# Paged attention with a residual chain: GpSimd rotates the new key before it rounds the values

### What does this kernel compute?

```python
q = _rmsnorm(q, q_norm_w)
k = _rmsnorm(k, k_norm_w)
q = _rope(q, pos)
k = _rope(k, pos)
kc = k_cache[block_table].reshape(bsz, L, HK, D)
vc = v_cache[block_table].reshape(bsz, L, HK, D)
k_all = jnp.concatenate([kc, k], axis=1)
v_all = jnp.concatenate([vc, v], axis=1)
...
scores = jnp.einsum('bqhd,bkhd->bhqk', q, k_all) * SCALE
scores = jnp.where(valid[:, None, None, :], scores, -1e+30)
probs = jax.nn.softmax(scores, axis=-1)
o = jnp.einsum('bhqk,bkhd->bqhd', probs, v_all)
o = o.reshape(bsz, seqlen, HQ * D)
return jnp.einsum('bse,de->bsd', o, Wo)
```

### Which lines change?

On GpSimd, the block that splits the values of step n, with its waits, moves from ahead of the key's block to behind it. No instruction, wait or count is added or dropped, and no other engine's order changes.

```diff
-                if is_turn(n, 1):
-                    pool.wait_ge(x2_done, C)
-                if works:
-
-                    if outs:
-                        hold(pool, pool_passed, pv_done, (n - 1) * JT)
-                    hold(pool, pool_passed, kv_in[p], 32 * (n // 2 + 1))
-                    rounded(vH[p][:, KT, :], kv[p][:, 1, :]).then_inc(v_hi, 1)
-                    rounded(vH[p][:, 0:KT, :], v_raw[p][:, :, :]).then_inc(v_hi, 1)
-                    hold(pool, pool_passed, v_hi, (n + 1) * 2)
-                    Gp.tensor_tensor(vL[p][:, KT, :], kv[p][:, 1, :], vH[p][:, KT, :].bitcast(FP32), ALU.subtract)
-                    Gp.tensor_tensor(vL[p][:, 0:KT, :], v_raw[p][:, :, :], vH[p][:, 0:KT, :].bitcast(FP32),
-                                     ALU.subtract).then_inc(v_lo, 1)
                 if begins:
 
                     row = bass.ds(m % B, 1)
...
                     Gp.tensor_scalar(k_rot[:, :], k_u[:, :], k_inv[:, 0:1], 1.0, ALU.mult, ALU.mult
                                      ).then_inc(k_ready, 1)
+                if is_turn(n, 1):
+                    pool.wait_ge(x2_done, C)
+                if works:
...
                 if works:
                     normalise(0)
                     normalise(1)
```

More of the change, by code:

```diff
@@ L366, in turn @@
                                      ).then_inc(k_ready, 1)
+                if is_turn(n, 1):
+                    pool.wait_ge(x2_done, C)
+                if works:
+                    if outs:
+                        hold(pool, pool_passed, pv_done, (n - 1) * JT)
+                    hold(pool, pool_passed, kv_in[p], 32 * (n // 2 + 1))
+                    rounded(vH[p][:, KT, :], kv[p][:, 1, :]).then_inc(v_hi, 1)
+                    rounded(vH[p][:, 0:KT, :], v_raw[p][:, :, :]).then_inc(v_hi, 1)
+                    hold(pool, pool_passed, v_hi, (n + 1) * 2)
+                    Gp.tensor_tensor(vL[p][:, KT, :], kv[p][:, 1, :], vH[p][:, KT, :].bitcast(FP32), ALU.subtract)
+                    Gp.tensor_tensor(vL[p][:, 0:KT, :], v_raw[p][:, :, :], vH[p][:, 0:KT, :].bitcast(FP32),
+                                     ALU.subtract).then_inc(v_lo, 1)
                 if works:
```

### What does the profiler show before the change?

The page is one execution under the profiler, slowest core; times in us unless marked ns, Lnnn a source line. Parts: engine busy times, 40 slices in busy tenths (PEclk is TensorE's granted clock), DMA queues, the critical chain, the costliest instruction groups (busy, mean ns, idle before and its releaser), DMA issues.

```text
span 1224.4 us, 30626 instructions
## 1 busy us (share of the span) xinstructions
PE 1198.3 (98%) x6904; PEld 1035.8 (85%) x6904; DVE 989.8 (81%) x2203; ACT 783.0 (64%) x1638; POOL 833.0 (68%) x1263
## 2 busy tenths in 40 slices
PE   6989999999999999999999999999999999999988
PEld 4768888888888888888888888888888888888877
DVE  7755788888888888888888888888888888888757
ACT  5546666666666666666666666666666666666644
POOL 4217777777777777777777777777777777777640
PEclk9989999999999999999999999999999999999999
DMA  5332233322333323333233332333332333323413
GB/s 197 99 81 67 70 86 86 86 70 80 85 87 85 79 70 86 85 86 86 62 87 85 86 85 67 81 86 85 87 77 72 87 85 86 78 71 82 154 69 138
DMA packets 234856, 106.63 MB, mean 87 GB/s; under 512 B 152657, under 2 KB 218450, under 8 KB 234706
## 3 DMA queue, kind: packets, MB, share of 16 engines
q1 hardware_dynamic: 232960, 104.56, 32.4%
q10 hardware_dynamic: 1874, 1.82, 0.5%
HBM read 104.20 MB, written 35.65 MB: 114 GB/s over the span
## 4 chain that ended last, share of the span: by engine, by line
PE 90%; DVE 2%; ACT 1%; issue 1%; ACTq 0%; DVEq 0%
PE p_o L64 33%; PE scores L64 22%; PE p_q L64 21%; PE turned L757 11%; PE turned L831 2%; DVE scores L592 1%; PE scores L822 1%; DVE ML L546 0%; ACT MH L443 0%; DVE bias L598 0%; PE turned L64 0%; PE scores L782 0%; DVE wL L566 0%; ACT wH L419 0%; ACT prob L450 0%
## 5 line engine op out<-in xcount | busy, mean ns | idle before, releaser
L450 ACT ACTIVATE prob<-scores,bias,q_inv 128x640 f32<-128x640 f32 x256 | 227.1, 887 | 297.5 <-DVE bias L598 297.5
L546 DVE TENSOR_TENSOR ML<-turned,MH 128x512 fp32r<-128x512 f32 x320 | 220.6, 690 | 108.6 <-ACT MH L443 107.0
L592 DVE CUSTOM_DVE_ANT_0 scores<-scores,late 128x640 f32<-128x640 f32 x256 | 211.9, 828 | 42.5 <-PE scores L64 34.1
L330 POOL TENSOR_SCALAR prob<-prob,den_inv 128x640 f32<-128x640 f32 x256 | 206.7, 808 | 15.7 <-DVE den_inv L603 13.0
L443 ACT CAST MH<-turned 128x512 fp32r<-128x512 f32 x320 | 179.3, 583 | 23.6 <-PE turned L757 23.6
L757 PE MATMUL turned<-ident,prob 128*128 128x128 f32 x1280 | 191.5, 272 | 1.0 <-DVE ML L546 1.0
L757 PEld LDWEIGHTS turned<-ident,prob 128*128 128x128 f32 x1280 | 159.0, 140 | 28.0 <-DVE ML L546 1.8
L64 PE MATMUL p_q<-wH,xH 128*128 (+1 forms) x512 | 178.3, 348 | 0.5 <-ACT kv L471 0.5
L64 PE MATMUL p_q<-wH,xL 128*128 (+1 forms) x512 | 173.1, 338 | 0.0
L64 PE MATMUL p_q<-wL,xH 128*128 (+1 forms) x512 | 172.7, 337 | 0.0
L64 PE MATMUL scores<-kH,qH 128*128 128x320 f32 x512 | 169.7, 332 | 1.1 <-DVE qL L546 1.0
(11 more groups left out here) (257 smaller groups left out, 2857.2 us busy)
## 6 DMA issues: line engine op xcount, KB each, us to landing
gathered<-in_kv_cache SPq DMA_DIRECT2D x1024, 32.0 KB, 2.1
wr<-in_wall SPq DMA_DIRECT2D x63, 320.0 KB, 3.3
k_raw<-gathered SPq DMA_DIRECT2D x64, 256.0 KB, 3.1
v_raw<-gathered SPq DMA_DIRECT2D x64, 256.0 KB, 3.9
xTs<-in_mask SPq DMA_DIRECT2D x4, 1024.0 KB, 6.8
rotation<-in_mask SPq DMA_DIRECT2D x4, 1024.0 KB, 5.3
xTs<-in_xT SPq DMA_DIRECT2D x2, 1024.0 KB, 12.2
out<-acc SPq DMA_DIRECT2D x8, 256.0 KB, 2.9
```

The costliest lines, as they stand in the source:

```text
L330: done = Gp.tensor_scalar(prob[p][:, h, :], prob[p][:, h, :], den_inv[p][:, h:h + 1], 1.0, ALU.mult, ALU.mult)
L450: A.activation(prob[p][:, h, :].rearrange("p (a k) -> p a k", a=2), scores[h % 2][:, :, 0:HALF], ACT.Exp, bias=bias[p][:, h:h + 1], scale= ...
L546: return V.tensor_tensor(o, full, high.bitcast(FP32), ALU.subtract)
L592: V.tensor_tensor_reduce(out=s, in0=s, in1=late[:, :, :], scale=1.0, scalar=LOWEST, op0=ALU.subtract, op1=ALU.max, accum_out=row_max[:, h: ...
```

### How fast was the old version?

| | |
|---|---|
| median of the runs | 1225.41 us |
| profiled execution, time | 1226.18 us |
| its span | 1224.4 us |
| mean granted clock of TensorE | 0.997 |
| TensorE busy | 1198.3 us (98%) |
| VectorE busy | 989.8 us (81%) |
| ScalarE busy | 783.0 us (64%) |
| GpSimd busy | 833.0 us (68%) |
| chain that ended last | TensorE 90%, VectorE 2%, ScalarE 1% |

### What happened to the run time?

Change in run time: +10.2%.

The kernel now takes 1351.3 us (1350.01 to 1352.58), 1.1021 times the time before, 95% interval 1.0998 to 1.1043. That is 126 us more, slower by 10%.

The account below looks back on a forecast made before the run. It took TensorE, busy 98%, as the bound, with GpSimd's queries' sum close behind. 61 turns x 2.1 us gave 128 us, less a few us, so about 125 us more: 1350 us, range 1330 to 1364.

Parts of the forecast that it names:

- The rotation cannot start earlier: On GpSimd the new key's rotation waits for ScalarE's square, so the rounding's old place, 2.99 us, becomes idle time.
- The sum of the queries ends 2.1 us later in its turn: On GpSimd, 2.99 us of rounding moved behind the rotation, less 0.87 us idle ahead of the sum, delays that sum.
- 0.87 us of idle time: GpSimd's average wait ahead of the queries' sum, 55.9 us over 64, claimed to absorb part of the moved rounding.
- TensorE waits nearly all of that: At the turning of the new queries TensorE was to lose nearly all of about 2.1 us a turn.
- The turned queries feed the query sums: Claimed chain from turned queries through query sums, inverse, bias and first exponential to the next key's copy and square.
- the loop closes: The chain from queries' sum to next key returns through GpSimd: 16.94 us a turn before, about 19.0 afterwards.
- 61 turns have it whole: Some 61 turns take the full 2.1 us, 128 us; extra TensorE work hides some in the first two.
- The way to end not slower: Key's square arrives about 2 us earlier without GpSimd rounding alongside, leaving 1228 us; within 2% had chance 0.04.
- that account: Follow-up forecasts: work put between rotation and queries' sum, less 0.87 us idle; 1227 us (128 values), 1298 us (512).

### Why was the prediction right?

Main cause: GpSimd's split of the values, 2.77 us a turn, used to run while GpSimd waited for the square of the next key, and now runs between the key's rotation and the sum of the rotated queries. TensorE turns those queries at once and had almost no slack there, so it now loses about 1.74 us at that place in 57 of 64 turns, 1.60 us on average, and the turn grows from 16.97 to 18.95 us. The growth times 63 is 125 of the 126 us. With the large part of the split moved on, behind the last normalising, into another wait, the kernel took 1229.83 us, though the split then ended later than ever; with the whole split behind the rotation but the queries' sum taken forward past the low weights and one head, 1273.81 us, so 77 of the 126 us came back. Most of the 48 us left were then lost at the turning of the probabilities, which waited for the last head's normalising (35.2 us over 61 turns): the queries' sum is not the only thing of GpSimd that TensorE takes with next to no slack.

Point by point:

- The change removes no work and adds none. Right: GpSimd's busy time is 833.0 us before and 839.8 us after, of 1225 and 1348 us. Average load did not decide the time.
- The rotation cannot start earlier, as it waits for the key's square and not for GpSimd. Right: the gap ahead of it grew from 0.45 to 3.25 us in the turn around 606 us, and to 220.3 us in all, before 32.9 us.
- The sum of the queries ends 2.1 us later in its turn, by 2.99 us of split less 0.87 us of idle time. Right in size, 2.11 us in that turn (from the start of the key's part to the end of the queries' sum 11.26 against 9.15 us), but the terms were others. The split took 2.77 us, since its small subtraction no longer runs beside VectorE (0.46 instead of 0.67 us); the idle time took up 0.91 us in that turn, and small differences in the normalising and around it 0.15 us; and the sum itself took 1.69 instead of 1.30 us, as it met a subtraction of VectorE, which was not foreseen. 2.77 - 0.91 - 0.15 + 0.40 = 2.11. On average over the span these two surprises are 0.20 us less (661 to 464 ns) and 0.36 us more (1304 to 1664 ns), and cancel in part. That the step came out at 2.1 us is to this extent luck.
- TensorE waits nearly all of that, and it is not made up. Right in the main: 1.60 us on average at the turning of the queries. Most of the rest of the 1.98 us was lost elsewhere, at the products with the values, where TensorE's weight loads waited 22.9 us for VectorE's low part of the probabilities, before 4.3 us.
- The turned queries feed the query sums, and so the loop closes. It closes, but this link is loosely told: the sums are made of squares of the unturned queries, which ScalarE takes up only after it has copied the turned ones. In the kernel after the turning starts at 618.12, the copy at 618.81, the squares at 619.29 and the sums at 620.10 us.
- The loop then takes about 19.0 us, 61 turns have it whole, and that gives about 125 us. Right: 18.95 us, 126 us. At the start of the attention TensorE lost less, as was said: its first two turnings of queries came 0.11 and 0.76 us behind the matmul before them, most others 1.97 us.
- The way to end not slower was that the key's square comes about 2 us earlier. It did not: from the queries' sum to the start of the next key's part it is 7.75 us after (618.06 to 625.81) and was 7.61 us before (615.39 to 623.00).

The reasoning left out one thing that did not matter in the full change and would have in a smaller one. With only the 128 new values behind the key, the idle time should have swallowed almost all of it (1227 us by that account), yet the kernel took 1283.7 us, because GpSimd's subtraction of the low weights then fell on a bias of VectorE, which took 1.10 instead of 0.16 us, and TensorE waited for VectorE's low part of the probabilities (61.6 us, before 4.3 us) and not for the queries. With only the 512 cached values behind the key it took 1305.82 us, near the 1298 us of that account, but there too TensorE waited longer for VectorE (67.1 us) than for the queries' sum (26.5 us, in 33 turns). With head 2 normalised ahead of that subtraction, the kernel with the 128 new values behind the key took 1240.35 us.

### What carries over to other kernels?

Idle time of an engine in a fixed order is worth something where it stands: work that fills a wait is nearly free (here 5 us in all for the 512 cached values), and the same work behind the wait lengthens the loop that the wait belongs to, however low the engine's busy share is. Before moving a block, find the next thing behind it that the bounding engine takes at once, and sum the time from the awaited event to there, less the idle time on the way. Where the sum is near zero, look also at what each shifted operation of GpSimd then meets on VectorE, as a collision can be the larger part. And when the first thing behind the block is relieved, look for the next one that is taken as directly, here the last head's normalising.

### What did the runs show of the hardware that was not expected?

A VectorE operation on one element per partition can last as long as the GpSimd operation that it meets. The bias (128x1, both inputs in SBUF) takes 0.16 us alone; it took 1.10 us when it was issued 0.48 us into a GpSimd subtraction of 1.57 us (with only the 128 new values behind the key), and ended within 0.01 us of it. Met by a GpSimd operation with one tensor as input, the normalising, it was held likewise (0.62 us, ended with it; same kernel with head 2 normalised earlier). The other way round, GpSimd's sum of the queries took 1.69 instead of 1.30 us when VectorE's subtraction for the cached keys had started 0.22 us before it (616.37 against 616.15 us). VectorE's timeline of the kernel after:

```profile
616.15 0.79 DVE L546 TENSOR_TENSOR kL<-k_raw,kH 128x512 fp32r<-128x512 f32 x1
```

The Trainium skill, "SBUF — State Buffer", section "Who interferes with whom", says that a VectorE instruction with two SBUF inputs contends with a GpSimd instruction that reads SBUF, that the shared pair of ports is locked exclusively, and that the order of issue decides who waits. The traces here agree for the bias: it ended with the GpSimd instruction in both cases, at 622.33 against 622.32 us and at 617.51 against 617.50 us. They agree too on the order of issue: in the one case it was VectorE that came second and was delayed, in the other GpSimd. GpSimd's sum was delayed by 0.39 us, though, less than the 0.57 us that VectorE's subtraction still ran, so this case does not show a lock up to the end.

The mean time of the biases was 202 ns before, 269 ns in the full change, and 512 ns with the small part alone behind the key. So the smallest move on GpSimd lost the most time in biases, and the cost of such a move is not in proportion to its size: about 0.9 us of work moved behind the key cost 58 us, the whole 2.77 us cost 126 us.
